# Two sorted parts, W_agg applied to the product, block 0 in fp32, and rings of 4 raw and 5 split chunks

## The edit

The raw ring has 4 slots and the split ring 5. Block 0 is multiplied in fp32, straight from the raw chunks and the normalized x (four buffers of it, six of x), so its chunks are not split; the high and low parts are those of the normalized x itself. W_agg is applied to each block's product, where a transpose stood: TensorE turns it in the same four matmuls, and the ReLU with its factor s moves from VectorE and ScalarE into four ScalarE activations. There are two sorted parts, blocks 0-9 and 10-15, so all blocks are sorted and the dense stage is gone. Six groups of the first part lie inside the products (ticks 391 to 506), six of its groups and the eight of the second behind them. bd and Wd are loaded on one queue, and waited for at the first group.

```diff
-RAW = 6
-RING = 4
+RAW = 4
+RING = 5
-PART_BLOCKS = ((0, 4), (4, 9), (9, 15))
+PART_BLOCKS = ((0, 10), (10, 16))
-START = [184, 212, 233, 254, 286, 313,
-         344, 361, 382, 404, 425, 446, 478,
-         548, 556, 564, 572, 580, 588, 596, 604]
-TAIL_G = FIRST_G[PARTS - 1]
+START = [391, 412, 436, 476, 498, 506, 516, 531, 539, 547, 555, 563,
+         571, 579, 587, 595, 603, 611, 619, 627]
+TAIL_G = min(g for g in range(NG) if START[g] >= TICKS)
...
             def load(t):
-                if t >= RAW:
-                    sp.wait_ge(adj_lo, t - RAW + 1)
+                old = t - RAW
+                if 0 <= old < CHUNKS:
+                    sp.wait_ge(adj_mm, old + 1)
+                if old >= CHUNKS:
+                    sp.wait_ge(adj_lo, old - CHUNKS + 1)
                 nc.sync.dma_start(raw[:, t % RAW], adj[t // CHUNKS, t % CHUNKS]).then_inc(raw_in[t % RAW], 16)
...
+            nc.gpsimd.dma_start(bdb[:], bd).then_inc(wd_in, 16)
             for h in range(HC):
                 nc.gpsimd.dma_start(wd[:, h], Wd[h]).then_inc(wd_in, 16)
...
                 act.wait_ge(raw_in[t % RAW], 16 * (t // RAW + 1))
-                if t >= RING:
+                if t >= CHUNKS + RING:
                     act.wait_ge(adj_mm, t - RING + 1)
                 nc.scalar.activation(a_hi[:, t % RING], raw[:, t % RAW], ACT.Copy).then_inc(adj_hi, 1)
-            for n in range(UNITS + WAVE):
...
+            for n in range(UNITS):
+                act.wait_ge(su_xn, (n + 1) * 2)
+                act.wait_ge(su_xn_pool, (n + 1) * 2)
+                nc.scalar.activation(xw_hi[:, n * TPB:(n + 1) * TPB, :], xn_f[n % XNB], ACT.Copy).then_inc(su_hi, 1)
...
-                    nc.scalar.activation(relu_t, agg[b % 2][:], ACT.Relu).then_inc(relu_done, 1)
+                    nc.scalar.copy(agg_t, agg[b % 2][:]).then_inc(agg_out, 1)
+                for k in range(TPB):
+                    b = block_at(t, ACT_RELU + k // 2)
+                    if b is not None:
+                        if k == 0:
+                            act.wait_ge(tb_mm, TB_N[(0, b)] + 1)
+                            if b >= 2:
+                                act.wait_ge(rec_out, 16 * TPB * (b - 1))
+                        n = b * TPB + k
+                        nc.scalar.activation(rec[:, b % 2, k, 0:C], tb[:, k * C:(k + 1) * C], ACT.Relu,
+                                             scale=s[:, n:n + 1]
+                                             ).then_inc(tb_free if k == TPB - 1 else relu_done, 1)
...
-                        nc.vector.scalar_tensor_tensor(
-                            rec[:, b % 2, k, 0:C], tb[:, k * C:(k + 1) * C], s[:, n:n + 1],
-                            xb[:, 0, k, :], ALU.mult, ALU.add).then_inc(x1_done, 1)
...
+                    nc.vector.tensor_tensor(rec[:, b % 2, :, 0:C], rec[:, b % 2, :, 0:C], xb[:, 0], ALU.add
+                                            ).then_inc(x1_done, 1)
...
+            for n in range(UNITS):
+                pe.wait_ge(su_xn, (n + 1) * 2)
+                pe.wait_ge(su_xn_pool, (n + 1) * 2)
+                for t in range(n * CPU, (n + 1) * CPU):
+                    pe.wait_ge(raw_in[t % RAW], 16 * (t // RAW + 1))
+                    for q in range(JB):
+                        j = t * JB + q
+                        mm = nc.tensor.matmul(agg[0][:], xn_f[n % XNB][:, j % TPB * C:(j % TPB + 1) * C],
+                                              raw[:, t % RAW, q, :], start=(j == 0), stop=(j == TILES - 1))
+                    mm.then_inc(adj_mm, 1)
             pe.wait_ge(small_in, 16 * len(smalls))
-            for n in range(UNITS + WAVE):
...
-            pe.wait_ge(w_lo, 1)
-            pe.wait_ge(low_done, 1)
-            pe.wait_ge(wd_in, 16 * HC)
+            pe.wait_ge(su_lo, UNITS)
...
-                    pe.wait_ge(relu_done, b + 1)
-                    turned(TB_N[(0, b)], [relu_t[:, k * P:(k + 1) * P] for k in range(TPB)])
+                    pe.wait_ge(agg_out, b + 1)
...
+                    for k in range(TPB):
+                        mm = nc.tensor.matmul(tb[:, k * C:(k + 1) * C], agg_t[:, k * P:(k + 1) * P], wagg[:],
+                                              start=True, stop=True)
+                    mm.then_inc(tb_mm, 1)
...
-                    for h in range(HC):
-                        mm = nc.tensor.matmul(agg[i % 2][:], hd[:, h, k * P:(k + 1) * P],
-                                              wd[:, h, u * BLOCK:(u + 1) * BLOCK], start=(h == 0), stop=(h == HC - 1))
-                    mm.then_inc(dense_mm, 1)
```

More of the change, by code:

```diff
@@ L30 @@
 CPU = TPB // JB
-WAVE = 3
+XNB = 4
+XB = 6
+AHEAD = RAW // CPU
 EPS = 1e-5
@@ L51 @@
 FIRST_G = [t // GT for t in T0] + [NG]
-PE_RT = 3
+PE_Z = 1
 PE_XT = 14
@@ L60 @@
 ACT_SKIP = 0
-ACT_RELU = 3
+ACT_AGG = 3
+ACT_RELU = 4
 ACT_XH = 17
@@ L65 @@
 DVE_X1 = 6
-DVE_AGGR = 10
-DVE_XN = 12
+DVE_AGGR = 7
+DVE_XN = 10
 DVE_XL = 18
@@ L77 @@
 SP_ZERO = 44
-DENSE = 2 * TPB
-PE_D = 38
-DVE_D = 38
 EX_T = 0
@@ L89 @@
 EX_OUT = (22, 23, 26, 27)
-START = [184, 212, 233, 254, 286, 313,
-         344, 361, 382, 404, 425, 446, 478,
-         548, 556, 564, 572, 580, 588, 596, 604]
-TAIL_G = FIRST_G[PARTS - 1]
-LOAD = [START[g] if g < TAIL_G else START[TAIL_G] + (g - TAIL_G) * GT for g in range(NG)]
-SP_DENSE = LOAD[-1] + GT
+START = [391, 412, 436, 476, 498, 506, 516, 531, 539, 547, 555, 563,
+         571, 579, 587, 595, 603, 611, 619, 627]
+TAIL_G = min(g for g in range(NG) if START[g] >= TICKS)
+LOAD = [START[g] if g < TAIL_G else
+        TICKS + (g - TAIL_G) * GT if g < FIRST_G[PARTS - 1] else
+        TICKS + SP_ZERO + E + (g - FIRST_G[PARTS - 1]) * GT for g in range(NG)]
 END = START[-1] + 32
@@ L115 @@
                + [(START[g] + EX_H[h], (1, g, h)) for g in range(NG) for h in range(HC)])
-TB_N = places([(at(b, PE_RT), (0, b)) for b in range(BLOCKS)] + [(at(b, PE_XT), (1, b)) for b in range(BLOCKS)]
+TB_N = places([(at(b, PE_Z), (0, b)) for b in range(BLOCKS)] + [(at(b, PE_XT), (1, b)) for b in range(BLOCKS)]
               + [(START[g] + EX_T, (2, g)) for g in range(NG)])
@@ L161, in build @@
         zrec = sb("zrec", [P, REC])
-        wcol = sb("wcol", [P, TILES])
         s = sb("s", [P, TILES])
@@ L197, in build @@
         pf = sb("pf", [P, TPB])
-        dw = sb("dw", [P, TPB, E])
         cnt = sb("cnt", [P, E])
@@ L215, in build @@
         low_f = eh[:, 1, 0, 0:P]
-        relu_t = tmp[:, 0, :]
+        agg_t = tmp[:, 0, :]
+        spare = recs0[:].rearrange("p a k c -> p (a k c)")
+        x_set = [xb[:, 0], xb[:, 1]] + [spare[:, i * TPB * C:(i + 1) * TPB * C].rearrange("p (k c) -> p k c", c=C)
+                                        for i in range(XB - 2)]
+        xn_f = [h_f[:, 0, :], h_f[:, 1, :], tmp[:, 0, :], tmp[:, 1, :]]
         raw_flat = raw[:].rearrange("p a b c -> p (a b c)")
-        hd = raw_flat[:, 0:HC * BLOCK].rearrange("p (h n) -> p h n", h=HC)
-        o = HC * BLOCK
+        o = 0
         recs = [recs0[:, 0], recs0[:, 1]]
@@ L225, in build @@
             o += GT * REC
[L226 to L235, removed]
+        ysum = [xb[:, 1], tmp[:, 1, :].rearrange("p (k c) -> p k c", c=C),
+                raw_flat[:, o:o + GT * C].rearrange("p (k c) -> p k c", c=C), xb[:, 0]]
+        assert o + GT * C <= RAW * JB * BLOCK
+        h_t = [h_f[:, h, :] for h in range(HC - 1)] + [agg_t]
         part = h_f[:, 0, :]
@@ L243, in build @@
         yb = [bank("yb0"), bank("yb1")]
-        smalls = [(wcol, w), (wagg, W_agg), (idn, ident), (wg, Wg), (b1c, b1), (bgb, bg), (bdb, bd),
+        smalls = [(s, w), (wagg, W_agg), (idn, ident), (wg, Wg), (b1c, b1), (bgb, bg),
                   (rnk, rank), (sel, pick), (starts_sb, starts), (run, starts), (tvec, tiles), (rows_i, rowid)]
@@ L251, in build @@
         s_done = sem("s_done")
-        x_in = [sem(f"x_in{i}") for i in range(2)]
+        x_in = [sem(f"x_in{i}") for i in range(XB)]
         su_st = sem("su_st")
@@ L258, in build @@
         su_xn_pool = sem("su_xn_pool")
-        su_tr = sem("su_tr")
-        su_xt = sem("su_xt")
-        su_xw = sem("su_xw")
         su_hi = sem("su_hi")
@@ L276, in build @@
         xs_in = sem("xs_in")
+        agg_out = sem("agg_out")
         relu_done = sem("relu_done")
@@ L311, in build @@
         y_out = [sem(f"y_out{i}") for i in range(len(ysum))]
[L312 to L315, removed]
         def last_hidden(n):
@@ L326, in load, with load_x @@
             def load(t):
-                if t >= RAW:
-                    sp.wait_ge(adj_lo, t - RAW + 1)
-                nc.sync.dma_start(raw[:, t % RAW], adj[t // CHUNKS, t % CHUNKS]).then_inc(raw_in[t % RAW], 16)
[L331 to L338, removed]
+                old = t - RAW
[3 more added lines that the diff above has]
+                    sp.wait_ge(adj_lo, old - CHUNKS + 1)
+                nc.sync.dma_start(raw[:, t % RAW], adj[t // CHUNKS, t % CHUNKS]).then_inc(raw_in[t % RAW], 16)
+            def load_x(n):
+                if n >= XB:
```

(190 more changed lines are left out.)

2 lines of the change are left out of this document (removed).

## The computation

```python
def _layernorm(x, eps=1e-05):
    m = jnp.mean(x, axis=-1, keepdims=True)
    v = jnp.var(x, axis=-1, keepdims=True)
    return (x - m) / jnp.sqrt(v + eps)

def _L0_gnn_ref(X, A_hat, w, W_agg):          # X 8192 x 128, A_hat 8192 x 8192, all fp32
    agg = jax.nn.relu(jnp.matmul(jnp.matmul(A_hat, X), W_agg))
    s = jax.nn.sigmoid(w)[:, None]
    return s * agg + (1.0 - s) * X

def _L0_ffn_ref(xf, W1, b1, Wg, bg, Wd, bd):  # C 128, HID 512, E 8
    H = jax.nn.gelu(xf @ W1 + b1, approximate=False)
    probs = jax.nn.softmax(H @ Wg + bg, axis=-1)
    assign = jnp.argmax(probs, axis=-1)
    out = jnp.zeros_like(xf)
    for e in range(8):
        y = H @ Wd[e] + bd[e]
        out = out + jnp.where((assign == e)[:, None], probs[:, e:e + 1] * y, 0.0)
    return out

x = x + _L0_gnn_ref(_layernorm(x), adj, w, W_agg)
x = x + _L0_ffn_ref(_layernorm(x), W1, b1, Wg, bg, Wd, bd)
```

## Baseline

| what | value |
|---|---|
| median of 3 runs (lowest to highest) | 1121.28 us (1120.38 to 1126.84) |
| the profiled execution's own time; its span | 1118.94 us; 1116.9 us |
| TensorE busy | 1032.9 us (92%) |
| VectorE busy | 845.1 us (76%) |
| ScalarE busy | 708.5 us (63%) |
| GpSimd busy | 264.4 us (24%) |
| moved by DMA; mean rate over the span | 308.44 MB; 276 GB/s |
| a_hi of a chunk on ScalarE, mean of 512 | 1060 ns |
| a_lo of a chunk on VectorE, mean of 512 | 1219 ns |

### Profiler output for the unedited kernel

How to read it: one execution, slowest core, us unless ns; L and a number is a source line. 1 busy time by engine, 2 the same in 40 slices (tenths; PEclk the granted TensorE clock), 3 DMA queues, 4 the chain that set the end, 5 groups by cost and what they waited for, 6 DMA issues and landing times.

```text
span 1116.9 us, 15830 instructions
## 1 busy us (share of the span) xinstructions
PE 1032.9 (92%) x5002; PEld 812.5 (73%) x5002; DVE 845.1 (76%) x1519; ACT 708.5 (63%) x845; POOL 264.4 (24%) x277
## 2 busy tenths in 40 slices
PE   4887999999998999999999989999999999985997
PEld 3765776767675777777877767777887877763596
DVE  4886978788888786868888787868787787864543
ACT  3656786767675858577676758676676667641142
POOL 6772102020202040403112030413122130301055
PEclk9998999999999999999999999999999999997999
DMA  6778999899989989897989798887989798924131
GB/s 241 261 254 329 323 328 316 320 325 321 333 292 329 337 280 334 283 331 254 323 301 336 244 346 315 300 308 265 331 272 318 270 324 301 316 102 124 32 95 32
DMA packets 102676, 308.44 MB, mean 276 GB/s; under 512 B 14491, under 2 KB 29220, under 8 KB 102595
## 3 DMA queue, kind: packets, MB, share of 16 engines
q1 hardware_dynamic: 94464, 291.73, 75.1%
q0 software_dynamic: 6400, 14.89, 3.5%
q10 hardware_dynamic: 1730, 0.81, 0.3%
HBM read 291.41 MB, written 17.53 MB: 277 GB/s over the span
## 4 chain that ended last, share of the span: by engine, by line
PE 58%; DVE 20%; POOL 9%; issue 5%; ACT 3%; DMA 3%; SPq 1%; ACTq 1%; DVEq 0%; POOLq 0%
PE agg L803 38%; DVE a_lo L562 11%; PE hb L850 8%; POOL records L452 6%; PE yb L919 5%; PE agg L931 2%; ACT a_hi L478 2%; POOL rstd L439 2%; PE hb L878 1%; PE tb L840 1%; DVE st L692 1%; DMA wd<-in_Wd 1%; DVE rec L688 1%; DVE rec L705 1%; PE yb L815 1%
## 5 line engine op out<-in xcount | busy, mean ns | idle before, releaser
L562 DVE TENSOR_TENSOR a_lo<-raw,a_hi 128x1024 fp32r<-128x1024 f32 x512 | 617.5, 1219 | 133.5 <-ACT a_hi L478 131.9
L478 ACT ACTIVATE a_hi<-raw 128x1024 fp32r<-128x1024 f32 x512 | 539.0, 1060 | 240.5 <-PE agg L803 200.2
L803 PE MATMUL agg<-a_hi,xw_hi 128*128 128x512 f32 x1024 | 423.3, 413 | 32.8 <-DVE a_lo L562 27.0
L803 PE MATMUL agg<-a_hi,xw_lo 128*128 128x512 f32 x1024 | 406.7, 397 | 0.0
L803 PE MATMUL agg<-a_lo,xw_hi 128*128 128x512 f32 x1024 | 406.3, 397 | 0.0
L803 PEld LDWEIGHTS agg<-a_hi,xw_hi 128*128 128x128 f32 x1024 | 194.1, 190 | 103.7 <-DVE a_lo L562 49.1
L803 PEld LDWEIGHTS agg<-a_hi,xw_lo 128*128 128x128 f32 x1024 | 193.7, 189 | 47.8
L803 PEld LDWEIGHTS agg<-a_lo,xw_hi 128*128 128x128 f32 x1024 | 194.2, 190 | 39.1
L452 POOL DMA_INDIRECT records<-rec,pos_b x60 | 74.7, 1245 | 508.8 <-DVE pos_b L750 495.1
L919 PEld LDWEIGHTS yb<-wd,eh 128*128 128x128 f32 x672 | 85.4, 191 | 6.6 <-issue 1.5
L919 PE MATMUL yb<-wd,eh 128*128 x672 | 88.1, 276 | 0.8 <-issue 0.4
(11 more groups left out here) (130 smaller groups left out, 733.8 us busy)
## 6 DMA issues: line engine op xcount, KB each, us to landing
raw<-in_adj SPq DMA_DIRECT2D x512, 512.0 KB, 5.2
xb<-in_x SPq DMA_DIRECT2D x32, 256.0 KB, 4.4
recs<-records SPq DMA_DIRECT2D x60, 132.0 KB, 4.4
records<-zrec SPq DMA_DIRECT2D x24, 132.0 KB, 3.3
raw<-records SPq DMA_DIRECT2D x24, 132.0 KB, 2.1
wd<-in_Wd POOLq DMA_DIRECT2D x4, 512.0 KB, 9.8
records<-rec,pos_b POOLq DMA_INDIRECT x60, 5.6
bdb<-in_bd ACTq DMA_DIRECT2D x1, 512.0 KB
```

The costliest lines, as they stand in the source:

```text
L478: nc.scalar.activation(a_hi[:, t % RING], raw[:, t % RAW], ACT.Copy).then_inc(adj_hi, 1)
L562: nc.vector.tensor_tensor(a_lo[:, t % RING], raw[:, t % RAW], a_hi[:, t % RING].bitcast(F32), ALU.subtract).then_inc(adj_lo, 1)
L803: mm = nc.tensor.matmul(agg[B % 2][:], wt[:, j, :], a[:, t % RING, q, :], start=(j == 0 and n == 0), stop=(j == TILES - 1 and n == 2))
```

## A guess before measuring

The prediction gave set-up, loop and tail each another limit and summed 1121 - 27 (set-up) - 26 (loop) + 7 (tail) = 1075 us, 8 times in 10 between 1047 and 1112 us.

## Measured

The edit cost 0.78% of the run time.

The kernel became slightly slower: 1130.18 us (median of 11 runs, 1125.57 to 1136.0) against 1120.94 us before (11 runs), a ratio of 1.0078 with a 95% interval of 1.0057 to 1.0099. The profiled execution's span is 1128.6 us against 1116.9 us.

A forecast was written before the change was run, and what follows sets the result against it.

The forecast's parts named there:

- I allow 1.1 us a block: Loop: slack the loads lose to the raw ring of 4, taking the loop from 852 us to 868 us.
- the small allowance: Loop: 1.1 us a block for the raw ring of 4, as most of the landing was thought queueing behind other loads.
- The rival: Loop: landing stays 5.2 us, four slots give 60 us a block, loop 936 us, total 1143 us, slower; slower by over 1%: 0.12.
- The loop without the ring: Loop before any ring allowance: 15 blocks at 54.4 us plus 36 us for 6 groups, 852 us.
- Set-up: Before block 1: no wait for Wd, less work for block 0; block 1 starts at 77 us, not 104.6: -27 us.
- Tail: After the loop: 14 groups at 6.8 us, block 15's routing partly hidden, and the drain; about 125 us against 118, +7 us.

## Looking back

### Why the prediction was wrong

The prediction was 1075 us, clearly faster, and 1130.18 us was measured. The main cause of the measured outcome is the raw ring of 4: with the rings of the kernel before put back (6 raw, 4 split) and all else as changed, the kernel took 1039.5 us, 91 us less. The raw slots are what counts there, for with 4 raw and 4 split slots it took 1134.88 us. The rest of the change is therefore a gain of 82 us (the kernel before took 1121.56 us on the same chip), and the small ring costs more than that.

- **The failed step: "I allow 1.1 us a block" for the raw ring, as slack that the loads lose.** It was worth 5.3 us a block over the 15 blocks of the loop (918.5 us with four raw slots, 839.2 us with six), 79 us in place of 17. Of the 55 us by which the forecast was missed, 50 lie in the loop (868 us forecast). A raw slot is busy from the issue of its load until the low part has been made. Four slots in turn give a chunk each 1.75 us (one turn of the chain: 4.62 us landing, 1.07 us high part, 1.24 us low part, 6.99 us with the gaps), while TensorE, when it sets the pace, takes a chunk each 1.66 us (53.1 us a block, with six slots). So the ring did not lose slack; it took the pace over from TensorE. At the 54.4 us a block that the prediction started from, a turn could last 6.8 us, which leaves 4.5 us for a landing: even with an undisturbed landing shortened to 4.6 us there was no slack left to give. And each time ScalarE or VectorE does a block's other work first, the next load starts later, with no full ring behind it to catch up from: the mean turn was 7.39 us (4.77 us landing, 2.28 us splits, 0.33 us waiting), which is the 59.1 us a block that was measured.
- **The reason given for the small allowance, that most of the landing is queueing behind other loads, was not borne out.** The median landing was 5.3 us with six raw slots, 5.1 with five and 4.6 to 4.8 with four in the changed kernel. A third of the slots gone took 0.5 to 0.7 us off. The shortest landing in the changed kernel, of the 384 of its 512 chunks that the trace pairs with a landing, is 3.2 us. The Trainium skill, page "SBUF — State Buffer", section "The DMA setup-cost knee", states a cost of roughly 2 us for each transfer that does not scale with its bytes. An estimate from the fit in that section of the Trainium skill is 3.2 us for 512 KB alone; the trace's shortest landing, 3.2 us, agrees, and the median lies 1.4 us above it.
- **The rival was right in mechanism, and in size partly by luck.** It said that four slots, each held for landing and two splits, make 60 us a block and that the kernel gets slower, 1143 us; it had a chance of 0.12. 59.1 and 1130 us were measured. It took the landing of before unchanged, 5.2 us, which is 0.4 us more than the mean that came (4.77 us), and no waiting between the steps, where 0.33 us a turn was measured: the two errors nearly cancel. The same arithmetic on six slots, 5.3 + 1.06 + 1.22 = 7.6 us over six, is 1.26 us a chunk: why two slots fewer cross the border.
- **The loop without the ring was judged nearly right.** Forecast were 852 us for 15 blocks and 6 groups; with six raw slots it was 839.2 us. A block fell to 53.1 us from 54.4, and what is left for the groups is 43 us where 36 was forecast.
- **Set-up: right by luck.** -27 us was forecast and -26.1 measured, but it was -37.3 us with six raw slots: set-up alone would have ended some 10 us earlier than forecast, and the small ring, for which nothing was allowed in set-up, took 11.2 us of that back. One price was misread: the 13.5 us for which TensorE was said to stand for the Wd transfer are that transfer's own length, and TensorE was idle for 5.4 us of them. That nothing waits for Wd itself any more was right. But right behind the first products of block 1 TensorE stood 6.06 us for x tiles that took 11.73 us to land while Wd was in flight (median 5.4 us for such a load); with six raw slots it stood 6.9 us. That Wd causes this was not tried.
- **Tail: +7 us forecast, +13.1 us measured.** It is the same with four raw slots and with six (131.4 and 131.7 us), so it is not the ring's. The prediction counted six groups with the loop; of the last two of them, which start at ticks 498 and 506, the products with Wd run at 1000 to 1015 us, behind the end of the last product of adj at 997.2 us. How much of the 6 us that explains was not measured.

That the ring is the cause and not the new work on ScalarE rests on two runs from opposite ends: the new work with six raw slots is 1039.5 us, and the old kernel with four raw slots alone went from 1121.56 to 1176.28 us.

### What to carry to other kernels

Size a ring by how long a slot is busy: time to landing as it is under load, plus every step until the slot is free, over the number of slots. Compare that with the pace of the engine that is to set the time, and leave room for delays: in this kernel, against a pace of 1.66 us a chunk, six slots at 1.26 us were enough, five at 1.48 us still lost 17 us, and four at 1.75 us lost 95 us. Slots do not exchange one for one between rings: the fifth raw slot was worth 79 us where the fifth split slot was worth 5 us, because the split ring lies behind the stage that starved.

### What the runs showed of the hardware

The landing of a 512 KB load fell little with fewer slots: 5.3, 5.1 and 4.8 us in the median with 6, 5 and 4 raw slots and 4 split slots. The loads in flight fell less than the slots: an estimate, mean landing over mean turn of a slot times the slots (blocks 2 to 10), is 3.2 loads with six (5.35 of 9.96 us) and 2.6 in the changed kernel with four (4.77 of 7.39 us), for with six slots a chunk that had landed waited 2.3 us in the mean for ScalarE and VectorE. The rate between 200 and 400 us fell from 337 to 298 GB/s, with the DMA engines busy for a share of 0.88 of that stretch even then: a busy share near nine tenths did not mean that the engines set the pace.
